# Counting 44 adjacency blocks on a second load in the tail instead of on their first load

**Profile.** One profiled execution on the slowest core, in us unless ns is written; L12 is line 12 of the kernel. 1 busy time (PEld: TensorE's weight loads), 2 busy tenths in 40 slices (PEclk: granted clock), 3 DMA queues, 4 the chain that ended last, 5 costly groups with the idle time before them and its releaser, 6 DMA issues.

```text
span 976.1 us, 12433 instructions
## 1 busy us (share of the span) xinstructions
PE 925.2 (95%) x4354; PEld 432.3 (44%) x4354; DVE 732.9 (75%) x1248; ACT 623.2 (64%) x905; POOL 0.2 (0%) x4
## 2 busy tenths in 40 slices
PE   2779999999999999999999999999999989999996
PEld 0334443443444444444444444444444435444453
DVE  7878888999999988887979797987777333343453
ACT  6889999999798796959586877675847130000001
POOL 0000000000000000000000000000000000000000
PEclk9899999999999999999999999999999999999999
DMA  9999999999999998989898999898989240000001
GB/s 382 397 412 422 420 405 400 422 421 421 412 403 399 407 376 322 414 293 390 317 378 338 408 360 400 332 382 325 370 297 364 103 172 22 22 12 12 33 33 45
DMA packets 42545, 298.78 MB, mean 306 GB/s; under 512 B 4720, under 2 KB 4976, under 8 KB 7024
## 3 DMA queue, kind: packets, MB, share of 16 engines
q1 hardware_dynamic: 42480, 297.95, 76.9%
HBM read 293.73 MB, written 4.19 MB: 305 GB/s over the span
## 4 chain that ended last, share of the span: by engine, by line
PE 81%; DMA 8%; ACT 5%; DVE 4%; issue 2%; DVEq 0%; ACTq 0%; SPq 0%
PE bank_first L946 33%; PE bank_unit L983 20%; PE bank_both L953 18%; DMA adj_ring<-adj_dram 8%; ACT signs L480 3%; PE bank_unit L973 2%; PE bank_again L953 2%; PE bank_z L918 2%; PE bank_again L973 1%; PE bank_first L973 1%; DVE f_ring L650 1%; DVE f_ring L645 1%; DVE unpacked L605 1%; PE bank_first L918 1%; ACT acc L414 1%
## 5 line engine op out<-in xcount | busy, mean ns | idle before, releaser
L946 PE MATMUL bank_first<-f_ring,h_parts 128*128 128x512 fp8e4 x1944 | 502.4, 383 | 36.7 <-DVE h_parts L633 21.5
L645 DVE SCALAR_TENSOR_TENSOR f_ring<-adj_ring,columns 128x2048 fp8e4<-128x2048 f32 x140 | 318.4, 2288 | 35.3 <-PE bank_both L953 26.9
L946 PEld LDWEIGHTS bank_first<-f_ring,h_parts 128*128 128x128 f16 x1944 | 190.3, 99 | 271.3 <-DVE h_parts L633 27.1
L472 ACT ACTIVATE signs<-adj_ring 128x2048 uint8<-128x2048 uint32 x140 | 267.5, 1911 | 41.3 <-DMA adj_ring<-adj_dram 39.9
L480 ACT ACTIVATE signs<-adj_ring 128x1024 uint8<-128x1024 uint32 x232 | 259.9, 1128 | 12.6 <-DMA adj_ring<-adj_dram 10.2
L953 PE MATMUL bank_both<-f_ring,x_parts 128*128 128x512 fp8e4 x856 | 255.5, 380 | 0.0
L983 PE MATMUL bank_unit<-unpacked,x_parts 128*128 128x512 fp8e4 x992 | 221.7, 381 | 3.8 <-DVE x_parts L739 2.9
L650 DVE TENSOR_SCALAR f_ring<-adj_ring 128x2048 fp8e4<-128x2048 f32 x119 | 144.8, 1222 | 25.0 <-PE bank_both L953 14.4
L983 PEld LDWEIGHTS bank_unit<-unpacked,x_parts 128*128 128x128 f16 x992 | 97.3, 98 | 119.0 <-issue 3.7
L700 DVE TENSOR_SCALAR unpacked<-packed 128x128 uint32<-128x128 uint32 (+1 forms) x340 | 61.9, 255 | 92.0 <-PE bank_unit L983 92.0
L953 PEld LDWEIGHTS bank_both<-f_ring,x_parts 128*128 128x128 f16 x856 | 83.9, 98 | 101.7 <-issue 1.1
(11 more groups left out here) (67 smaller groups left out, 313.3 us busy)
## 6 DMA issues: line engine op xcount, KB each, us to landing
adj_ring<-adj_dram SPq DMA_DIRECT2D x266, 1024.0 KB, 7.9
x_parts<-adj_dram SPq DMA_DIRECT2D x6, 1024.0 KB, 24.5
acc<-x_dram SPq DMA_DIRECT2D x4, 1024.0 KB, 9.9
adj_ring<-x_dram SPq DMA_DIRECT2D x1, 4096.0 KB, 12.9
out_dram<-adj_ring SPq DMA_DIRECT2D x16, 256.0 KB, 2.0
w_sb<-w_dram SPq DMA_DIRECT2D x1, 64.0 KB, 20.3
b_sb<-b_dram SPq DMA_DIRECT2D x1, 64.0 KB, 22.7
```

Of the source, the lines that this page charges most:

```text
L472: nc.scalar.activation(signs[:, SCALAR_TOOK[i] % 2, :], words, ACT.Sign, accum_out=filled_direct[:, k:k + 1]).then_inc(scalar_took, 1)
L645: nc.vector.scalar_tensor_tensor(out=to, in0=word, scalar=1.0, in1=code.broadcast_to([P, CHUNK]), op0=ALU.is_equal, op1=ALU.mult, saturate ...
L946: last = nc.tensor.matmul(bank_first[v.row % 2][:, :], part[:, v.c * TPC + t, :], adj_tile, start=i == FIRST_OF[v.row] and t == 0 and part ...
```

**Old kernel.**

| | us |
|---|---|
| time, median of 3 runs (978.07 to 979.21) | 978.56 |
| the profiled execution's own time | 978.23 |
| span of its trace | 976.1 |
| TensorE matmul (PE) busy | 925.2 |
| VectorE (DVE) busy | 732.9 |
| ScalarE (ACT) busy | 623.2 |

**Reference program.**

```python
def _L0_gnn_ref(x, adj, W, b):
    neigh1 = adj @ x
    x1 = jax.nn.swish(neigh1 @ W + b)
    neigh2 = adj @ x1
    x2 = jax.nn.swish(neigh2 @ W + b)
    return x2
h = jnp.maximum(_layernorm(x, axis=-1), 0.0)
x = x + _L0_gnn_ref(h, adj, L0_gnn_W, L0_gnn_b)      # x is 8192 x 128, W is 128 x 128
```

**Modification.** In the main part, ScalarE no longer counts the packed and lone blocks of rows 2 and 3 nor the 13 side blocks (chunk 0 of rows 2 to 14). They are loaded a second time in the tail, with the four blocks of row 0 that were loaded again at the end before, into four slots that lie in the place of h's parts, which the tail no longer reads. ScalarE counts them ahead of the Silu calls, as many by each tail row as `LATE_BY` says, one for every seven unpacked tiles. A load of the main part waits for ScalarE only where the block before it in its slot was counted there. The comparison of the counts moves from ahead of the tail to the thirteenth tail row, the flag from the sixth row to the fourteenth. The sync queue asks for the late blocks between the stores of the tail.

```diff
--- before.py
+++ after.py
...
             14: [(0, 10, "again"), (0, 11, "again")], 15: [(0, 12, "again"), (0, 13, "again")]}
-END_COUNTS = [(0, c, "count") for c in (0, 1, 14, 15)]
+LATE_ROWS = (2, 3)
+LATE_KINDS = ("side",)
+LATE_SLOTS = 4
+LATE_TILES = 7
 MADE_BY_SCALAR = (9, 11, 13)
...
 TAIL_ROWS = (2, 3, 4, 5, 6, 7, 1, 8, 14, 9, 0, 10, 11, 12, 15, 13)
-TAIL_FLAG = 6
+TAIL_FLAG = 14
...
-    if phase in (1, RB):
+    if phase == 1:
         return {"neigh": -1, "z": -1, "bias": 0, "swish": 0, "low": 1}
...
         return [(0, c, kind_of(0, c)) for c in range(CH)]
-    if row == RB:
-        return END_COUNTS
     runs = [[c for c in (2 * g, 2 * g + 1) if c >= row] for g in range(row // 2, GR)]
...
-VISITS = [Visit(n, at, *v) for n in range(RB + 1) for at, v in enumerate(phase_visits(n))]
+VISITS = [Visit(n, at, *v) for n in range(RB) for at, v in enumerate(phase_visits(n))]
+MAIN = len(VISITS)
+
+
+def counted_late(v):
+
+    return v.kind in LATE_KINDS or v.kind in ("pack", "lone") and v.row in (0,) + LATE_ROWS
+
+
+LATE_OF = [i for i, v in enumerate(VISITS) if counted_late(v)]
+VISITS += [Visit(RB, at, VISITS[i].row, VISITS[i].c, "count") for at, i in enumerate(LATE_OF)]
...
+def running_sum(counts):
+
+    total, out = 0, []
+    for n in counts:
+        total += n
+        out.append(total)
+    return out
+
+
 BY_SCALAR = [v.row == 0 and v.kind == "first" and v.c in MADE_BY_SCALAR for v in VISITS]
-COUNTED = [v.row > 0 and v.kind != "first" or v.kind in ("again", "count") for v in VISITS]
+COUNTED = [not counted_late(v) and (v.row > 0 and v.kind != "first" or v.kind in ("again", "count")) for v in VISITS]
 VECTOR_TOOK = running(v.kind != "count" and not a for v, a in zip(VISITS, BY_SCALAR))
...
 AGAIN_OF = [i for i, v in enumerate(VISITS) if v.kind == "again"]
-LOAD_SLOT = [i % (SLOTS + MORE_SLOTS) if i < CH else i % SLOTS for i in range(len(VISITS))]
+MAIN_SLOTS = SLOTS + MORE_SLOTS
+LOAD_SLOT = [i % MAIN_SLOTS if i < CH else i % SLOTS for i in range(MAIN)]
+LOAD_SLOT += [MAIN_SLOTS + i % LATE_SLOTS for i in range(len(LATE_OF))]
 SLOT_BEFORE = [max((j for j in range(i) if LOAD_SLOT[j] == LOAD_SLOT[i]), default=None) for i in range(len(VISITS))]
...
                                            if v.kind in ("lone", "both", "side", "again"))}
+DIRECT = len(COUNT_COLUMN)
+COUNT_COLUMN.update({MAIN + k: COUNT_COLUMN[i] for k, i in enumerate(LATE_OF) if i in COUNT_COLUMN})
...
 TAIL_UNITS = [(t, i) for t, (_, units) in enumerate(TAIL_ITEMS) for i in range(len(units))]
+TAIL_TILES = running_sum(sum(TPC if is_lone(row, g) else GT for u in units for g in u) for row, units in TAIL_ITEMS)
+LATE_BY = [min(len(LATE_OF), tiles // LATE_TILES) for tiles in TAIL_TILES]
...
+        late_ring = h_parts[:, :, :, :].rearrange("p a t u -> p (a t u)").bitcast(f32)
+
         def loaded(i):
             s = LOAD_SLOT[i]
+            if s >= MAIN_SLOTS:
+                return late_ring[:, (s - MAIN_SLOTS) * CHUNK:(s - MAIN_SLOTS + 1) * CHUNK]
             return ring[:, s, :] if s < SLOTS else more_ring[:, (s - SLOTS) * CHUNK:(s - SLOTS + 1) * CHUNK]
...
-            for i, v in enumerate(VISITS):
+            def load_block(i):
+
+                v, before = VISITS[i], SLOT_BEFORE[i]
+                if before is not None:
+
+                    if not BY_SCALAR[before] and VISITS[before].kind != "count":
+                        sp.wait_ge(vector_took, VECTOR_TOOK[before])
+                    if BY_SCALAR[before] or COUNTED[before]:
+                        sp.wait_ge(scalar_took, SCALAR_TOOK[before])
+                sp.dma_start(loaded(i), adj[v.row, v.c]).then_inc(chunk_loaded[LOAD_SLOT[i]], 16)
+
+            for i in range(MAIN):
                 if i in (2, 4):
...
                     sp.dma_start(b_sb[:, :], b.partition_broadcast(P)).then_inc(w_loaded, 16)
-                before = SLOT_BEFORE[i]
-                if before is not None:
-
-                    sp.wait_ge(vector_took, VECTOR_TOOK[before])
-                    if SCALAR_TOOK[before]:
-                        sp.wait_ge(scalar_took, SCALAR_TOOK[before])
-                sp.dma_start(loaded(i), adj[v.row, v.c]).then_inc(chunk_loaded[LOAD_SLOT[i]], 16)
-
-            sp.wait_ge(vector_took, VECTOR_TOOK[-1])
-            sp.wait_ge(scalar_took, SCALAR_TOOK[-1])
+                load_block(i)
+
+            sp.wait_ge(vector_took, VECTOR_TOOK[MAIN - 1])
+            sp.wait_ge(scalar_took, SCALAR_TOOK[MAIN - 1])
             sp.dma_start(x_all, x_v).then_inc(x_reloaded, 16)
+            sp.wait_ge(visit_used, USED[LAST_OF[RB - 1]])
+            asked = 0
             for t, (rb, _) in enumerate(TAIL_ITEMS):
+                while asked < min(LATE_BY[t] + LATE_SLOTS, len(LATE_OF)):
+                    load_block(MAIN + asked)
+                    asked += 1
                 sp.wait_ge(residual_added, t + 1)
...
             high_part_and_root(0)
-            for i, v in enumerate(VISITS):
+            for i, v in enumerate(VISITS[:MAIN]):
                 if v.phase == 0 and v.c % 2 == 0 and v.c // 2 + 1 < LN_PIECES:
                     high_part_and_root(v.c // 2 + 1)
-                if v.at == 0 and v.phase in (1, RB):
+                if v.at == 0 and v.phase == 1:
                     copy_x1_sums(v.phase - 1)
...
                         swish(v.phase - 1)
+            copy_x1_sums(RB - 1)
+            swish(RB - 1)
             for t in range(RB):
+                for k in range(LATE_BY[t - 1] if t else 0, LATE_BY[t]):
+                    count(MAIN + k)
                 sc.wait_ge(z_biased, RB + t + 1)
...
             piece_variances(1)
-            for i, v in enumerate(VISITS):
-                if v.kind != "count" and not BY_SCALAR[i]:
+            for i, v in enumerate(VISITS[:MAIN]):
+                if not BY_SCALAR[i]:
                     take(i)
...
                     continue
-                if v.phase == RB:
-                    continue
                 place = x1_places(v.phase)
...
-
-            ve.wait_ge(z_biased, RB)
-            ve.wait_ge(vector_took, VECTOR_TOOK[-1])
-            ve.wait_ge(scalar_took, SCALAR_TOOK[-1])
-            ve.wait_ge(pack_steps, len(PACK_STEPS))
...
-            step(5, nc.vector.scalar_tensor_tensor(out=found[:, 2:3], in0=found[:, 0:1], scalar=found[:, 1:2],
-                                                   in1=found[:, 3:4], op0=ALU.add, op1=ALU.add))
+            def compare_counts():
+
+                ve.wait_ge(z_biased, RB)
+                ve.wait_ge(vector_took, VECTOR_TOOK[-1])
+                ve.wait_ge(scalar_took, SCALAR_TOOK[-1])
+                ve.wait_ge(pack_steps, len(PACK_STEPS))
...
+                step(5, nc.vector.scalar_tensor_tensor(out=found[:, 2:3], in0=found[:, 0:1], scalar=found[:, 1:2],
+                                                       in1=found[:, 3:4], op0=ALU.add, op1=ALU.add))
...
                 tail_sum(t)
+                if t == TAIL_FLAG - 2:
+                    compare_counts()
                 if t and len(TAIL_ITEMS[t][1]) == 1 or t == 1:
...
-            for i, v in enumerate(VISITS):
+            for i, v in enumerate(VISITS[:MAIN]):
                 if v.phase == 1 and v.at == 0:
...
                     side_rounds(i)
-                elif v.kind != "count":
+                else:
                     rounds(i)
-                if not v.phase or v.phase == RB:
+                if not v.phase:
                     continue
...
```

More of the change, by code:

```diff
@@ L174 @@
 LONE_3_AT = {TAKE_AFTER[i]: n for i, n in LONE_2_AT.items()}
-PACK_STEPS = [(i, k) for i in range(len(VISITS))
+PACK_STEPS = [(i, k) for i in range(MAIN)
               for k, at in enumerate((PACK_3_AT, LONE_3_AT, PACK_2_AT, LONE_2_AT, PACK_1_AT)) if i in at]
@@ L236, in graph_block @@
         ln_a, ln_b, ln_c, ln_r, ln_n = (ln_space[:, (6 + i) * KT:(7 + i) * KT] for i in range(5))
-        filled_direct = sb("filled_direct", [P, len(COUNT_COLUMN)], f32)
-        ones_direct = sb("ones_direct", [P, len(COUNT_COLUMN)], f32)
+        filled_direct = sb("filled_direct", [P, DIRECT], f32)
+        ones_direct = sb("ones_direct", [P, DIRECT], f32)
         filled = sb("filled", [P, len(FULL_GROUP), 4], f32)
@@ L265, in graph_block @@
         w_loaded = sem("w_loaded")
-        chunk_loaded = [sem(f"chunk_loaded{i}") for i in range(SLOTS + MORE_SLOTS)]
+        chunk_loaded = [sem(f"chunk_loaded{i}") for i in range(MAIN_SLOTS + LATE_SLOTS)]
         vector_took = sem("vector_took")
@@ L867, in _ @@
-            step(4, nc.vector.scalar_tensor_tensor(out=ones_sum[:, :], in0=ones_sum[:, :], scalar=0.25,
-                                                   in1=filled[:, :, 1], op0=ALU.mult, op1=ALU.not_equal,
-                                                   accum_out=found[:, 3:4]))
-            step(5, nc.vector.scalar_tensor_tensor(out=found[:, 2:3], in0=found[:, 0:1], scalar=found[:, 1:2],
-                                                   in1=found[:, 3:4], op0=ALU.add, op1=ALU.add))
```

(18 more changed lines are left out.)

**Outcome.** Change in run time: -0.38%.

The changed kernel takes 974.98 us (median of 7 runs, 974.41 to 976.96), the kernel before 979.55 us in the same comparison: a ratio of 0.9962, with a 95% interval from 0.9952 to 0.9971, or 2.8 to 4.7 us less. Ratio and interval are taken over all runs, and a ratio is not the quotient of the two medians. In a second comparison it took 974.54 us against 978.04 us, a ratio of 0.9965 (0.9953 to 0.9976), 3.5 us less. The forecast was 975.7 us, 2.9 us less. The profiled execution after took 974.41 us, with a span of 972.4 us.

The account below looks back on a forecast made before the run. The prediction took the DMA, whose main-part blocks are still needed in full, to bound the gain: 978.6 - 2.0 (main part) - 0.9 (tail's start) = 975.7 us, range 972.8 to 979.0.

Parts of the forecast that it names:

- before 400 us, as the forecast had it: Whole kernel: from 400 us TensorE is never idle, so only idle time before that or at the tail's start can be saved.
- The tail's start: Start of the tail: VectorE no longer waits for four last counts and the comparison; TensorE regains 0.9 us of unpacking wait.
- The main part: Blocks of rows 2 to 4: with the DMA at 421 GB/s they come 1.5 + 0.5 = 2.0 us earlier.
- the 1.5 us that the forecast took for that stretch: Loads just before 150 us: DMA at 421 in place of 395 GB/s for 25 us, blocks 1.5 us earlier.
- the step that turned bytes into time one for one: Main part: a higher DMA rate brings the blocks of rows 2 to 4 earlier, 2.0 us, taken whole off the kernel's time.
- The loads as the limit: Main part: the gain is bounded by the DMA, which its blocks still need in full; 421 GB/s is the best shown.
- the 8.1 us: TensorE's idle time between 150 and 250 us, blocks of rows 2 to 4, with DMA at 419 GB/s and VectorE busy 95%.
- Nothing lost in the tail: Tail: 44 counts, some 109 us of ScalarE, fit, Silu calls hardly come late, and the moved comparison costs nothing.
- The feared way to a slower kernel: Tail: counts hold up a Silu and VectorE's unpacking, half a microsecond in each of ten rows, 981 us; slower 0.12.

**Why the prediction was right, and what its sum was made of.**

The change moved 40 of ScalarE's counts out of the main part into the tail, on a second load, and moved the wait for the last four counts and the comparison away from the tail's start. The forecast was 2.9 us less: 2.0 us because the loads of the main part would run at the DMA's full rate, 0.9 us because TensorE would no longer wait for unpacking at the tail's start, and nothing lost in the tail. Measured were 3.7 us (ratio 0.9962, 0.9952 to 0.9971) and, once more, 3.5 us (0.9965, 0.9953 to 0.9976).

**The main cause** is in two places. Between the start of the kernel and the z product with which the tail begins (a z product is a row's product with W), four traces of kernels with the 40 counts in the main part take 778.45, 779.36, 779.42 and 780.90 us, four without them 777.58, 777.60, 777.71 and 777.96 us: means of 779.53 and 777.71 us, 1.8 us apart, and no trace of one kind among those of the other. All of it arises in the first 300 us, and so before 400 us, as the forecast had it: from row 5's z product to that first one of the tail each trace takes 480.08 or 480.09 us. The size rests on these traces, which differ by up to 2.5 us within one kind; by its time alone the kernel before with the 40 counts left out is not clearly faster (977.05 against 978.36 us, ratio 0.9990, 0.9978 to 1.0001). From there to the next z product, six traces without the four counts and the comparison in between take 26.13 to 26.38 us, four with them 27.47 to 27.50 us: 1.1 us or a little more. Together that is 2.9 us, the sum that was forecast, and near the lower end of the measured interval (2.8 to 4.7 us).

**The tail's start: right in kind, 1.1 us and not 0.9.** With only the four last counts and the comparison moved the kernel took 977.01 us against 978.36 us (0.9978, 0.9965 to 0.9992, or 0.8 to 3.4 us less); the 1.1 us are read from the traces. The 0.9 us were read from a stretch in which the lower clock hid part of the wait. In a trace with the full clock there TensorE waited 2.6 us for unpacking, and yet the next unit began the same time after the z product, since it was VectorE, held by the four counts, that set it. This is the waits view of TensorE, 770 to 800 us, first of the kernel before and then of a kernel with the same tail and no lower clock at this place (engine, line, what it waited for: us in total, times, longest):

```profile
PE bank_unit L983 <- DVE x_parts L739: 2.9, 1, 2.9
PE bank_unit L983 <- DVE unpacked L700: 0.9, 1, 0.9
```

```profile
PE bank_unit L989 <- DVE x_parts L745: 2.9, 1, 2.9
PE bank_unit L989 <- DVE unpacked L706: 2.6, 1, 2.6
```

A wait that stands behind slow work shows less than what its cause costs.

**The main part: the size came out, the way to it only in part.** ScalarE's counts did starve the loads. Without the 40 counts the DMA moved 420 or 421 GB/s from 125 to 150 us, with them 395 to 410. By row 3's z product the three kernels with the counts that had come to row 0 on time stood at 218.82, 218.92 and 219.33 us, the changed kernel at 217.64 us (TensorE's timeline; the chain of waits has these products 0.16 us later): 1.2 to 1.7 us, near the 1.5 us that the forecast took for that stretch. But the step that turned bytes into time one for one was too simple for what follows, since there the changed kernel waits longer itself. This is TensorE's timeline at its wait for VectorE in row 4 (start us, us, what; in brackets the idle time before it), of the kernel before, of one that counts alike and keeps its full clock there, and of the changed kernel:

```profile
234.37 1.01 PE L946 MATMUL bank_first<-f_ring,h_parts 128*128 128x512 fp8e4 x2 [2.31 <-DVE f_ring L645]
```

```profile
234.17 0.59 PE L952 MATMUL bank_first<-f_ring,h_parts 128*128 128x512 fp8e4 x2 [1.69 <-DVE f_ring L651]
```

```profile
233.30 0.59 PE L991 MATMUL bank_first<-f_ring,h_parts 128*128 128x512 fp8e4 x2 [2.47 <-DVE f_ring L689]
```

The two with the full clock go on 234.17 - 233.30 = 0.87 us apart, and they stay so: 778.45 - 777.58 = 0.87 us by the tail's first z product. Against the kernel with the 40 counts left out, which had lost time early, it is 0.5 us. Neither is 2.0. TensorE's idle time from 150 to 250 us only went from 8.10 to 7.75 us, and to 6.29 us in a second execution of the changed kernel, which came to that stretch later.

The rest of the 1.8 us came with the clock: of the four traces with the 40 counts, the three with a lower clock at about 235 us reach the tail's first z product 0.9, 1.0 and 2.5 us later than the fourth. From the end of the wait in row 4 to that row's z product the three take 24.29 us each and the fourth, like the four without the counts, 23.24 us: 1.05 us for the lower clock. (The one that is 2.5 us later had also come to row 0 late.) The forecast had no such term; that the 1.8 us came so near to its 2.0 is in part luck. These are the windows of the kernel before, of one that counts alike, and of the changed kernel:

```profile
233.00:239.00 6.00, 4.63 (x14) 1.83 (x15) 5.90 (x12) 5.23 (x11) 0.00 (x0) 0.72 1.02 423
```

```profile
233.00:239.00 6.00, 4.83 (x23) 2.25 (x24) 5.90 (x12) 5.67 (x11) 0.00 (x0) 1.00 1.02 425
```

```profile
233.00:239.00 6.00, 5.70 (x27) 2.66 (x28) 5.90 (x14) 5.71 (x11) 0.00 (x0) 1.00 1.01 419
```

In the first one TensorE ran 14 matmuls in 4.63 us, in the second 23 in 4.83 us: it had fallen to 1.2 GHz behind the wait of 2.3 us. The wait's length does not tell the two apart: the changed kernel waited 2.47 us at that place and kept its full clock. Three of five traces with counts of rows 2 and 3 in the main part show this, none of five without them. With so few it stays open whether the counts bring the lower clock about or whether it fell so. It is open too which of the counts cost the time: with only the 13 side blocks' counts moved out, the DMA moved 398 GB/s from 125 to 150 us, and yet that kernel's trace reaches the tail's first z product at 777.64 us, like the changed kernel's; its time was 976.01 us (0.9977, 0.9963 to 0.9991).

**A second effect was not forecast: lost time can be made up.** Of two executions of the changed kernel, one came to the z product of row 0 at 61.15 us, the other, after a lower clock just before, at 62.75 us. At the z product of row 3 they stand 0.02 us apart. These are the chains of waits of the two:

```profile
61.15 1.14 PE bank_z L963 x8
...
217.80 0.89 PE bank_z L963 x8
```

```profile
62.75 1.14 PE bank_z L963 x8
...
217.78 0.89 PE bank_z L963 x8
```

A kernel with the counts in the main part that came to row 0 at 62.48 us stood at 220.39 us there, 1.4 us behind one that had come at 61.13 us (218.98 us) and kept that distance up to the tail. There ScalarE is busy 98 us of the 100 from 100 to 200 us. That a free ScalarE is what lets a kernel catch up is a reading of so few traces, and not a rule: the kernel with the 40 counts left out, which came to row 0 at 62.74 us, was still 1.2 us behind the changed kernel at row 3, and 0.4 us at row 4.

**The loads as the limit: right.** With the loads of rows 2 and 3 cut to half their bytes the changed kernel took 970.54 us, 4.4 us less than with whole ones, and TensorE's idle time from 150 to 250 us fell to 2.90 us. That is why taking half of ScalarE's work in this stretch away gave back so little of the 8.1 us: the DMA at 421 GB/s and VectorE at 95% stand right behind ScalarE. The Trainium skill, "DMA: Bandwidth & Descriptors", section "Where 436 GB/s comes from", puts the ceiling of the SBUF ports at 435 GB/s and says that HBM binds loads lower, at about 358 GB/s per core. The traces agree with the first and not, for one core running alone, with the second: 421 GB/s over 100 us, and 425 GB/s in the fullest of the 40 equal slices of any trace.

**Nothing lost in the tail: right.** The feared way to a slower kernel was that the counts ahead of the Silu calls would make them late, and VectorE's unpacking behind them. VectorE waits for Silu 3.5 us at the longest, and TensorE waits for nothing in the tail but the 2.9 us that it waited before. From the tail's first z product to its last the changed kernel takes 185.83 us, and with the 40 counts put back into the main part 185.84 us.

**What is left over.** 3.5 or 3.7 us were measured, 2.9 us are placed. The last store was a suspect, since it is 0.8 us shorter in the trace after. With the last three stores left out in both kernels they took 975.17 us (6 runs, 0.9955, 0.9942 to 0.9967) and 971.58 us (5 runs, 0.9924, 0.9911 to 0.9936): the medians are 3.6 us apart, the ratios 3.0 us. That speaks against the store and does not rule it out. The remaining 0.6 to 0.8 us lie inside the interval of the ratio, and no cause for them is shown.

**What to carry to other kernels.**

Work that only checks can go where its engine idles, even at the price of a second load: 42 MB more from HBM and some 100 us of ScalarE in the tail cost nothing here, where TensorE set the pace. Before counting on what it frees, look at which limits stand right behind the freed engine: here the DMA at its full rate and VectorE at 95% left a fraction of the idle time to gain. And look for a fixed barrier at the border of two stages; moving one comparison and the four counts that it waited for was worth 1.1 us.

**What the runs showed of the hardware.**

- For the last store of 256 KB the sync queue waited from 1.8 to 3.9 us, in eight traces of nearly the same kernel. A span that differs by 1 us in single traces can be this alone. The Trainium skill, "DMA: Bandwidth & Descriptors", section "Anatomy of one DMA — SWDGE (gpsimd) path", gives about 2.0 us of fixed cost for a transfer that GpSimd issues. This store is issued by the sync queue, and the eight traces lie from 0.2 us below that figure to nearly twice it.
- TensorE's granted clock falls to 1.2 GHz at different places in executions of one kernel: at the z product of row 0 in one of the two traces of the changed kernel and not in the other, and from 770 to 800 us in nine of ten traces (granted clock 0.94) and not in the tenth (1.00). In row 4 a fall cost 1.05 us each time (24.29 against 23.24 us).
- The unaltered kernel before ran from 976.46 to 981.46 us in 29 runs. A gain of 0.3% needed comparisons of many runs, and the place of it was read from the times of the z products in the traces, which show in which rows two executions part. They are no exact measure either: two traces of the changed kernel reach the tail's first z product at 777.58 and 777.60 us, two of kernels that are alike up to the tail at 779.36 and 780.90 us.
